# A mixture-of-experts kernel: each row carries its weight, and rows are turned two tiles ahead

## The edit

A row carries its weight in a second extra column. Once the two best logits of a batch are there, their difference goes through a tanh on ScalarE, and two small copies write the first and the second weight into the columns; the scatter of a batch waits for them. The move of an answer to y_sb multiplies by that column. A closing then adds the two answers with two sums over 256 columns, in place of four weighted sums over 128. The rows of a tile are turned two tiles ahead (one before), with three buffers xT_sb (two before). The tables that place work in the lists are set anew.

```diff
-W = D + 1
+W = D + 2
-S_AT = {7: 0, 8: 3, 9: 6, 10: 9, 11: 13, 12: 15, 13: 17, 14: 20, 15: 22}
+S_AT = {7: 0, 8: 4, 9: 4, 10: 7, 11: 10, 12: 12, 13: 16, 14: 19, 15: 21}
...
-C_AT = {5: 4, 6: 12, 7: 17, 8: 21, 9: 28, 10: 28}
+G_AT = {5: 3, 6: 11, 7: 13, 8: 19, 9: 23, 10: 24}
+C_AT = {5: 3, 6: 8, 7: 14, 8: 20, 9: 23, 10: 24}
...
-A_AT = [0, 0, 1, 6, 8, 10, 18, 22, 24, 27, 31, 33, 36, 40, 47, 55]
+A_AT = [0, 0, 3, 7, 10, 13, 16, 23, 26, 27, 31, 33, 37, 42, 45, 47]
...
-        xT_sb = [sb(f"xT_sb{k}", [P, P]) for k in range(2)]
+        xT_sb = [sb(f"xT_sb{k}", [P, P]) for k in range(3)]
...
             def scatter(b, k):
                 if k == 0:
                     pool.wait_ge(slots_ready, b + 1)
+                    pool.wait_ge(gate_ready, b + 1)
...
+            def gate(b):
+                act.wait_ge(rd_ready, b + 1)
+                tiles = slice(MB[b] - BATCHES[b], MB[b])
+                act.activation(rth[:, tiles], rd[:, tiles], ACT.Tanh, scale=0.5).then_inc(rth_ready, 1)
+                act.wait_ge(rth_ready, b + 1)
+                for top, half in ((0, 0.5), (1, -0.5)):
+                    last = act.activation(xw[top][:, tiles, D + 1], rth[:, tiles], ACT.Copy, scale=half, bias=0.5)
+                last.then_inc(gate_ready, 1)
...
             def move_x(n):
-                at_least(act, z_ready, n - 1)
-                act.activation(xT_sb[n % 2][:], bank_x[:, n % 4 * P:(n % 4 + 1) * P], ACT.Copy).then_inc(xT_moved, 1)
+                at_least(act, z_ready, n - 2)
+                act.activation(xT_sb[n % 3][:], bank_x[:, n % 4 * P:(n % 4 + 1) * P], ACT.Copy).then_inc(xT_moved, 1)
...
-                act.activation(y_sb[n % YR][:], bank_y[n % 2][:, 0:D], ACT.Copy).then_inc(y_moved, 1)
+                act.activation(y_sb[n % YR][:], bank_y[n % 2][:, 0:D], ACT.Copy, scale=xs[n % XR][:, D + 1:W]).then_inc(y_moved, 1)
...
+            move_x(1)
             for n in range(NSLOT):
-                if n + 1 < NSLOT:
-                    move_x(n + 1)
                 gelu(n)
+                if n + 2 < NSLOT:
+                    move_x(n + 2)
...
             def turn_x(n):
-                at_least(pe, xT_moved, n - 3)
+                at_least(pe, xT_moved, n)
...
+            turn_x(1)
             for n in range(NSLOT):
                 up(n)
-                if n + 1 < NSLOT:
-                    turn_x(n + 1)
+                if n + 2 < NSLOT:
+                    turn_x(n + 2)
...
             def choose(b):
                 for t in range(t0, t0 + m):
                     link(dve.max(mx[:, t, :], logit[:, t, :]), wait=(t == t0 + m - 1))
+                dve.tensor_tensor(rd[:, t0:t0 + m], mx[:, t0:t0 + m, 0], mx[:, t0:t0 + m, 1], ALU.subtract)\
+                    .then_inc(rd_ready, 1)
...
-            def weights():
-                dve.wait_ge(rth_ready, 1)
-                dve.tensor_scalar(wts[:, 0, :], rth[:], 0.5, 0.5, ALU.mult, ALU.add)
-                link(dve.tensor_scalar(wts[:, 1, :], rth[:], -0.5, 0.5, ALU.mult, ALU.add))
...
             def close(j):
-                    for k in range(2):
-                        last = dve.scalar_tensor_tensor(z[:, k, 0:D], src[2 * k], w[k][0], x2[:, 2 * j + k, 0:D],
-                                                        ALU.mult, ALU.add)
-                    last.then_inc(za_ready, 1)
+                    dve.tensor_tensor(z[:, :, 0:D], yg[j % GR][:, :, 0, :], x2[:, 2 * j:2 * j + 2, 0:D], ALU.add)\
+                        .then_inc(za_ready, 1)
                     dve.wait_ge(za_ready, j + 1)
-                    for k in range(2):
-                        last = dve.scalar_tensor_tensor(z[:, k, 0:D], src[2 * k + 1], w[k][1], z[:, k, 0:D],
-                                                        ALU.mult, ALU.add)
-                    last.then_inc(z_done, 1)
+                    dve.tensor_tensor(z[:, :, 0:D], yg[j % GR][:, :, 1, :], z[:, :, 0:D], ALU.add).then_inc(z_done, 1)
```

More of the change, by code:

```diff
@@ L78 @@
 SR = 8
-S_AT = {7: 0, 8: 3, 9: 6, 10: 9, 11: 13, 12: 15, 13: 17, 14: 20, 15: 22}
[L83 to L86, removed]
-C_AT = {5: 4, 6: 12, 7: 17, 8: 21, 9: 28, 10: 28}
-WTS_AT = 36
+S_AT = {7: 0, 8: 4, 9: 4, 10: 7, 11: 10, 12: 12, 13: 16, 14: 19, 15: 21}
+Q_AT = {7: 0, 8: 4, 9: 4, 10: 7, 11: 10, 12: 14, 13: 17, 14: 18, 15: 22}
+H_AT = {9: 0, 10: 1, 11: 5, 12: 6, 13: 8, 14: 11, 15: 14}
+T_AT = {8: 0, 9: 3, 10: 5, 11: 7, 12: 11, 13: 13, 14: 15, 15: 17}
+X_AT = {6: 3, 7: 4, 8: 12, 9: 12, 10: 16, 11: 17, 12: 25, 13: 27, 14: 27, 15: 29}
+G_AT = {5: 3, 6: 11, 7: 13, 8: 19, 9: 23, 10: 24}
+C_AT = {5: 3, 6: 8, 7: 14, 8: 20, 9: 23, 10: 24}
 TURN = {1: [0, 1], 2: [2, 3], 3: [4, 5], 4: [6, 7]}
@@ L94 @@
 WARM0 = 14
[L98 to L102, removed]
-A_AT = [0, 0, 1, 6, 8, 10, 18, 22, 24, 27, 31, 33, 36, 40, 47, 55]
-EARLY = {22: [0, 1], 24: [2, 3], 25: [4, 5], 30: [6], 31: [7, 8], 32: [9], 35: [10], 36: [11], 37: [12], 52: [13, 14], 56: [15], 57: [16], 61: [17], 63: [18, 19]}
-P_AT = {0: 53, 1: 54, 2: 56, 3: 57, 4: 59, 5: 60, 6: 61, 7: 63, 8: 64, 9: 66, 10: 67, 11: 69, 12: 70, 13: 70}
+Y_AT = [54, 54, 55, 55, 57, 57, 60, 62, 64, 67, 68, 68, 68, 68, 70, 70]
+Z_AT = [55, 56, 58, 59, 61, 62, 64, 65, 66, 67, 69, 70]
+R_AT = [59, 60, 61, 63, 64, 65, 66, 68, 70, 70]
+T0_AT = [27, 28, 30, 30, 30, 30, 31, 36]
+O_AT = {0: 62, 1: 63, 2: 66, 3: 66, 4: 70, 5: 70, 6: 70, 7: 70, 8: 70}
+A_AT = [0, 0, 3, 7, 10, 13, 16, 23, 26, 27, 31, 33, 37, 42, 45, 47]
+EARLY = {23: [0], 24: [1, 2], 27: [3], 28: [4, 5], 29: [6], 31: [7], 32: [8, 9], 34: [10], 35: [11, 12], 43: [13, 14], 44: [15], 45: [16], 47: [17], 48: [18], 49: [19, 20], 51: [21], 60: [22]}
+P_AT = {0: 53, 1: 54, 2: 56, 3: 57, 4: 59, 5: 61, 6: 63, 7: 64, 8: 65, 9: 66, 10: 68, 11: 69, 12: 70, 13: 70, 14: 70}
 POOL = []
@@ L169, in ema_moe_kernel @@
         slots = sb("slots", [P, TOP, NT], i32)
-        rd, rth, wts = sb("rd", [P, NT]), sb("rth", [P, NT]), sb("wts", [P, TOP, NT])
+        rd, rth = sb("rd", [P, NT]), sb("rth", [P, NT])
         iota_e = sb("iota_e", [P, E])
@@ L230, in ema_moe_kernel @@
         ss_ready, rs_ready, x2_ready = sem("ss_ready"), sem("rs_ready"), sem("x2_ready")
+        gate_ready = sem("gate_ready")
         route, second_ready = sem("route"), sem("second_ready")
@@ L368, in _ @@
         def _(pool):
-            pool.memset(blank[:, :, 0:D], 0.0).then_inc(const, 1)
+            pool.memset(blank[:], 0.0).then_inc(const, 1)
             pool.memset(ident[:], 0.0).then_inc(const, 1)
@@ L513, in head @@
                 tanh_v(i + 1)
+                for b in range(NB):
+                    if CE[b] == i - 2 and b not in G_AT:
+                        gate(b)
                 for e in TURN.get(i - 1, []):
@@ L526, in _ @@
                 head(i)
+            for b in range(NB):
+                if CE[b] == HEAD - 2 and b not in G_AT:
+                    gate(b)
             move_x(0)
+            move_x(1)
             for n in range(NSLOT):
-                if n + 1 < NSLOT:
-                    move_x(n + 1)
                 gelu(n)
+                if n + 2 < NSLOT:
+                    move_x(n + 2)
                 if n >= 1:
@@ L542, in _ @@
                         second(i - 1)
-                if n == WTS_AT:
-                    act.wait_ge(rd_ready, 1)
-                    act.activation(rth[:], rd[:], ACT.Tanh, scale=0.5).then_inc(rth_ready, 1)
+                for b in G_AT:
+                    if G_AT[b] == n:
+                        gate(b)
                 for j in range(NCH + 2):
@@ L623, in up @@
                     cols = slice(c * P, (c + 1) * P)
-                    last = pe.matmul(bank_z[n % 2][:, cols], w1_now[n % WR][:, cols], xT_sb[n % 2][:],
+                    last = pe.matmul(bank_z[n % 2][:, cols], w1_now[n % WR][:, cols], xT_sb[n % 3][:],
                                      start=True, stop=True)
@@ L900, in _ @@
             append_rest()
-            dve.tensor_tensor(rd[:], mx[:, :, 0], mx[:, :, 1], ALU.subtract).then_inc(rd_ready, 1)
             dve.wait_ge(w2_moved, E)
@@ L906, in _ @@
                     .then_inc(xb_ready, 1)
-            weights()
             assert steps[0] == PREP
@@ L917, in close @@
                     at_least(dve, zsq_ready, j)
-                    src = [yg[j % GR][:, i // 2, i % 2, :] for i in range(4)]
-                    w = [[wts[:, top, 2 * j + k:2 * j + k + 1] for top in range(2)] for k in range(2)]
-                    for k in range(2):
-                        last = dve.scalar_tensor_tensor(z[:, k, 0:D], src[2 * k], w[k][0], x2[:, 2 * j + k, 0:D],
-                                                        ALU.mult, ALU.add)
-                    last.then_inc(za_ready, 1)
+                    dve.tensor_tensor(z[:, :, 0:D], yg[j % GR][:, :, 0, :], x2[:, 2 * j:2 * j + 2, 0:D], ALU.add)\
+                        .then_inc(za_ready, 1)
                     dve.wait_ge(za_ready, j + 1)
-                    for k in range(2):
```

(4 more changed lines are left out.)

## What the kernel has to compute

```python
def attn(x):                    # a damped moving average along the sequence
    k = ema_kernel(delta, alpha, beta, gamma, S)
    out = irfft(rfft(x, 2 * S) * rfft(k, 2 * S))[..., :S]
    return silu(out + x * omega)

def ffn(flat):                  # 4096 rows of 128, 8 experts of width 512
    logits = flat @ router_w.T + router_b
    topk_vals, topk_idx = top_k(logits, 2)
    topk_w = softmax(topk_vals)
    out = zeros_like(flat)
    for e in range(8):
        cw = sum(where(topk_idx == e, topk_w, 0), -1)
        y = gelu(flat @ w1[e].T + b1[e]) @ w2[e].T + b2[e]
        out = out + y * cw[:, None]
    return layernorm(out + flat, ln_w, ln_b)

x = layernorm(x + attn(x))
x = layernorm(x + ffn(x))
```

## The kernel as it stood

| | before |
|---|---|
| median of 3 runs (lowest to highest) | 254.57 us (253.44 to 255.09) |
| profiled execution: its own time | 254.04 us |
| profiled execution: span | 252.3 us |
| PE busy | 192.8 us (76%) |
| POOL busy | 169.4 us (67%) |
| ACT busy | 158.8 us (63%) |
| DVE busy | 143.3 us (57%) |
| mean granted TensorE clock | 0.917 |

### Profiler output for the unedited kernel

The page is one execution under the profiler, slowest core; times in us unless marked ns, Lnnn a source line. Parts: engine busy times, 40 slices in busy tenths (PEclk is TensorE's granted clock), DMA queues, the critical chain, the costliest instruction groups (busy, mean ns, idle before and its releaser), DMA issues.

```text
span 252.3 us, 6294 instructions
## 1 busy us (share of the span) xinstructions
PE 192.8 (76%) x1549; PEld 181.3 (72%) x1549; DVE 143.3 (57%) x652; ACT 158.8 (63%) x642; POOL 169.4 (67%) x192
## 2 busy tenths in 40 slices
PE   2997927979999759989389999999969988940000
PEld 1886917869999749989379989999959877830000
DVE  5689999559666766420593000000077898889820
ACT  3254352299987666577347666777759998964420
POOL 7137857857788878777877777777747767874220
PEclk9999985799999997999979999999999999995555
DMA  4905754446776474766168878777589899633110
GB/s 114 376 34 129 209 160 116 119 126 177 185 216 182 122 212 116 182 176 178 52 193 226 225 219 257 221 219 230 168 271 293 258 281 308 200 117 95 42 42 0
DMA packets 37373, 44.44 MB, mean 176 GB/s; under 512 B 5603, under 2 KB 25323, under 8 KB 37083
## 3 DMA queue, kind: packets, MB, share of 16 engines
q1 hardware_dynamic: 33019, 35.16, 50.9%
q0 software_dynamic: 4320, 8.89, 10.0%
HBM read 31.99 MB, written 12.04 MB: 175 GB/s over the span
## 4 chain that ended last, share of the span: by engine, by line
PE 25%; DMA 16%; DVE 16%; issue 14%; POOL 10%; ACT 8%; SPq 6%; POOLq 1%; ACTq 0%; DVEq 0%
PE bank_z L624 10%; PE bank_y L633 9%; DMA answers<-y_sb,xs 7%; POOL answers L409 6%; DMA xs<-slots_in 5%; DMA x_sb<-in_xT 4%; ACT gt L485 3%; POOL rs_d L429 2%; PE bank_z L602 2%; DVE h L720 2%; POOL slots_in L400 2%; PE bank_x L616 2%; SPq L259 1%; PE bank_s L582 1%; SPq L317 1%
## 5 line engine op out<-in xcount | busy, mean ns | idle before, releaser
L624 PE MATMUL bank_z<-xT_sb,w_now 128*128 128x128 f32 x568 | 80.6, 286 | 7.1 <-ACT xT_sb L478 6.9
L409 POOL DMA_INDIRECT answers<-y_sb,xs x71 | 70.2, 989 | 20.3 <-issue 13.8
L485 ACT ACTIVATE gt<-bank_z,w_now 128x128 f32<-128x128 f32 x284 | 81.3, 382 | 0.1
L633 PE MATMUL bank_y<-w,gt 128*128 x568 | 78.8, 283 | 2.1 <-ACT gt L485 2.1
L400 POOL DMA_INDIRECT slots_in<-xw,slots x64 | 64.1, 1002 | 21.0 <-issue 16.9
L624 PEld LDWEIGHTS bank_z<-xT_sb,w_now 128*128 128x128 f32 x568 | 70.3, 195 | 10.5 <-ACT xT_sb L478 9.6
L633 PEld LDWEIGHTS bank_y<-w,gt 128*128 128x128 f32 x568 | 70.6, 195 | 5.3 <-issue 3.5
L478 ACT ACTIVATE xT_sb<-bank_x 128x128 f32<-128x128 f32 x71 | 19.9, 280 | 37.1 <-PE bank_x L616 36.9
L921 DVE SCALAR_TENSOR_TENSOR z<-yg,wts,xw 128x128 f32<-128x128 f32 x32 | 10.0, 349 | 39.2 <-DMA yg<-answers 37.7
L429 POOL TENSOR_TENSOR rs_d<-ve_d,power 128x4 f32<-128x4 f32 x17 | 18.5, 1089 | 19.2 <-DVE ve_d L959 14.4
L493 ACT ACTIVATE y_sb<-bank_y 128x128 f32<-128x128 f32 x71 | 21.9, 308 | 1.8 <-PE bank_y L635 1.8
(11 more groups left out here) (139 smaller groups left out, 249.1 us busy)
## 6 DMA issues: line engine op xcount, KB each, us to landing
w_now<-in_w1b SPq DMA_DIRECT2D x71, 258.0 KB
xs<-slots_in SPq DMA_DIRECT2D x71, 64.5 KB
yg<-answers SPq DMA_DIRECT2D x16, 256.0 KB, 3.3
xb<-in_w2n SPq DMA_DIRECT2D x2, 1024.0 KB, 8.2
out<-o_sb SPq DMA_DIRECT2D x16, 128.0 KB, 2.6
x_sb<-in_xT SPq DMA_DIRECT2D x3, 512.0 KB, 8.7
answers<-y_sb,xs POOLq DMA_INDIRECT x71
slots_in<-xw,slots POOLq DMA_INDIRECT x64, 3.4
```

The lines of the kernel that those rows point to most:

```text
L409: pool.indirect_dma_start(out=y_dram, out_offset=bass.IndirectOffsetOnAxis(ap=xs[n % XR][:].bitcast(i32)[:, D:D + 1], axis=0), in_=y_sb[n ...
L485: last = act.activation(gt[n % 2][:, cols], bank_z[n % 2][:, cols], ACT.Gelu, bias=w1_now[n % WR][:, FF + c:FF + c + 1])
L624: last = pe.matmul(bank_z[n % 2][:, cols], w1_now[n % WR][:, cols], xT_sb[n % 2][:], start=True, stop=True)
L633: pe.matmul(yb, gt[n % 2][:, c * P:(c + 1) * P], w2[:, bass.ds(e + c * P, P)], start=(c == 0), stop=False)
```

## Forecast, written ahead of the run

Bounds: through the tiles, TensorE close to full and GpSimd issuing indirect transfers singly; after the last answer, closings back to back on VectorE. Sum: 254.57 - 3.0 (closings) - 1.5 (turning) = 250.1 us, range 245.0 to 255.0.

## Timing with the edit

The kernel now needs 1.5% more time.

The kernel after took 257.57 us (median of 4 runs, 257.26 to 259.54), the kernel before 254.8 us in the same runs (253.44 to 255.09). The ratio is 1.0154, 95% interval 1.011 to 1.0198: slower, by 1.5% (the two medians alone stand 1.1% apart). The profiled execution took 257.59 us and has a span of 255.9 us.

A forecast was written before the change was run, and what follows sets the result against it.

The forecast's parts named there:

- TensorE's wait for xT_sb: In the tiles: turning rows two tiles ahead removes a quarter of TensorE's 6.6 us wait for xT_sb, a gain of 1.5 us.
- I count 3.0 us: Tail: each closing loses about 0.4 us of VectorE, some 6 us over 16, of which 3.0 us can be had.
- The added work: Per batch: a tanh and two small copies on ScalarE, one VectorE subtraction, and the scatters' wait on them; counted as nothing.
- The new places: Shifted places of routing work may close or open gaps; counted as nothing, with the range widened.
- The rival of the prediction: Tile loop: gates stall ScalarE ahead of GELUs, starving TensorE; six stalls of about 1.5 us, 259 us; slower by over 1%: 0.09.

## Looking back

### Why the prediction was wrong

The prediction gave 250.1 us, 1.8% faster, in a range of 245.0 to 255.0 us. The kernel took 257.57 us against 254.8, 1.5% slower.

The main cause is the turning of rows two tiles ahead. With the turning alone put on the kernel before, the time rose by 3.1% (median 260.57 against 253.55 us; the four runs scatter from 257.18 to 262.66); taken out of the changed kernel it gave back about 4 us (ratio to the kernel before 0.9986 in place of 1.0154). TensorE works off its list in order, and a turn that stands a tile earlier waits for rows that are still on their way, with matmuls behind it that could run. In the changed kernel one such wait took 2.80 us, until 135.38 us. TensorE's granted clock was then 0.66 of full speed over 5 us, and the next two groups of eight matmuls took 2.07 and 1.79 us. With the turning taken back the wait was 0.21 us, the clock stayed whole, and they took 1.15 and 1.11 us. The two kernels were level ahead of this wait (0.2 us apart, at 131.5 us) and 3.4 us apart two tiles behind it, and the last closing started 3.8 us apart. The rows were late in both, because SyncE had four writes to issue ahead of their load; the turning decided what TensorE could do meanwhile. The turning also brought a copy that stands behind the GELU, and a wait of each turn for the copy of the tile before. These were always changed together with it, so their shares are not known; at the wait that cost 2.80 us it was the rows that came last.

- Failed, and the costliest: "TensorE's wait for xT_sb, 6.6 us in 8 waits ... I count a quarter, 1.5 us". The wait did go from the up matmuls, but the turns now wait 4.5 us for copies of ScalarE, and 4.2 us for rows where it was 3.6. The turning cost about 4 us in place of bringing 1.5: the sign of this term was wrong. It was priced by the wait that it takes away, and not by what now stands in front of whom in the list.
- Failed: "I count 3.0 us" for the closings. That a closing loses 0.4 us of VectorE was right (two sums of 0.43 us for two pairs of 0.62), and that closings run back to back was right too. But before the change two limits lay close to the same 3.41 us: VectorE's work, and a loop from closing to closing. In it VectorE's variance (ve_d) goes to a power on GpSimd, and the power comes back to VectorE for the last norm, the product zl of the next closing and the next variance. The power ended at 233.43 us and VectorE's sums beside it at 233.47, so VectorE hid the power. With less work VectorE waits 0.43 to 0.56 us for it in each of the last closings, and the spacing became 3.51 us. The wide sums alone on the kernel before, with the weights left out, changed nothing (ratio 1.0015, interval 0.9981 to 1.0049). With the product zl taken out of the loop, behind ve_d, the spacing fell to 3.03 to 3.09 us where no answer stood in GpSimd's way, and the changed kernel took 254.05 us. VectorE then works back to back again, and 3.03 us is 0.38 us under 3.41, which is what the two sums save. The old sums with this product moved were not run.
- The added work, counted as nothing: with the weights in rows and the wide sums, at the old places and without the turning, the kernel was 0.8% slower than before (255.29 against 253.55 us). The copy to y_sb went from 308 to 409 ns, 7 us of ScalarE, and leaving its multiply out changed the ratio only from 1.0154 to 1.0135 (interval 1.0074 to 1.0197), so it is not shown to cost anything and not shown to be free. What the gates, the subtraction and the wider rows cost each is open.
- The new places, for which the range was widened: they help. With the old ones the changed kernel was 1% slower (1.0261), and without the turning they are worth 0.9% (0.9986 against 1.0078).
- The rival of the prediction, gates that stall ScalarE and so TensorE to 259 us, came near the time by another way. In the changed kernel's waits from 55 to 230 us a gate's tanh waited 0.6 us once. A list did block on something not yet there, but it was TensorE's.

Laid out in steps from the kernel before to the changed one, by the ratios: weights in rows and wide sums +0.8%, new places -0.9%, turning +1.7%. Each step starts where the last one ended, so that they come to the 1.5% measured is no check of them. The order matters: at the old places the turning cost 1.8% with the weights in rows, and 3.1% on the kernel before.

### What to carry to other kernels

Before work is taken from an engine that runs back to back, follow the loop from one step to the next through every engine: where another path is as long, the gain is nil, and the instruction to move is one on that path. In a list that is worked off in order, prefetching a step sooner helps only if its input is there by then; look at when each transfer is issued and lands, at what the issuing engine has to do ahead of it, and at what stands behind the wait. When a wait vanishes from one line, look for it at the line in front. And do not judge by the sum of the waits: here 8.7 us of them went with the slower kernel and 9.2 us with the faster.

### What the runs showed of the hardware

- The same power of 128x4 on GpSimd took 1.01 us while VectorE stood idle. At the last closings it took 1.03 to 1.05 us beside sums of 128 columns with a constant (0.29 us each), 1.08 to 1.10 us beside the old weighted sums (0.35 us each), and 1.15 to 1.18 us beside the wide sums (0.43 us each): the longer VectorE's instruction beside it, the later it ended. Earlier ones, which lay beside other work too, took 1.04 to 1.31 us. The Trainium skill, "SBUF — State Buffer", section "Who interferes with whom", states that a VectorE instruction with two SBUF inputs contends with a GpSimd instruction that reads SBUF, and that the later one blocks until the first is done; the trace agrees that the power takes longer, by up to 0.17 us at the last closings, but not on the blocking. In the kernel after, a second sum ran its usual 0.43 us (232.15 to 232.58 us) inside a power that ran from 231.84 to 233.02 us.
- A ScalarE copy of 128x128 whose scale is a column of memory took 409 ns, with no scale 311 ns, 0.1 us more. The Trainium skill, "ScalarE: Activation LUTs", section "What ACT_TABLE_LOAD costs", puts each such operand at about 93 ns; the trace agrees.
- On VectorE, a scalar_tensor_tensor of 128x128 took 0.35 us with a weight of each row and 0.29 us with a constant.
- A wait of 2.80 us cost TensorE its clock afterwards: granted 0.66 over the next 5 us, matmuls at close to the 1.2 GHz level first (eight in 2.07 us) and back at the 2.4 GHz level by 139.3 us (eight in 1.06 us). With the turning alone on the kernel before, two waits of 3.87 and 3.79 us close together left it at 0.50 from 125 to 130 us, the 1.2 GHz level.
